# Zero matmuls on TensorE in the pauses of the first and the last batch of a gated cross-attention kernel

## The edit

A tile of zeros of 128 x 512 is set by GpSimd among the first constants. TensorE multiplies its first 128 columns with all 512 into bank 7, which no one reads before its next proper writer; this is done 2 times at the start, 3 times ahead of the transposes of the right-hand side in step 0, 2 times ahead of the feed-forward norm's transpose of batch 0, 2 times ahead of its logits, 3 times ahead of the last batch's first softmax transposes of the second attention, and 4 times ahead of the last batch's transpose of the int8 levels.

```diff
+        zeros = sb("zeros", [P, 512])
...
+        IDLE = bank[7]
...
         def settled(eng):
-            eng.wait_ge(pool_set, 13)
+            eng.wait_ge(pool_set, 14)
...
             g.memset(minus_half[:, :], -0.5).then_inc(pool_set, 1)
+            g.memset(zeros[:, :], 0.0).then_inc(pool_set, 1)
...
-            pool.wait_ge(pool_set, 8)
+            pool.wait_ge(pool_set, 9)
...
             settled(pe)
 
+            def idle_passes(n):
+
+                for i in range(n):
+                    t.matmul(IDLE[:, :], zeros[:, 0:P], zeros[:, :], start=True, stop=True)
+
+            def at_rest(b, first, n):
+
+                if type(b) is int and b == first:
+                    idle_passes(n)
+
+            idle_passes(2)
+
             def norm_t(b, par, N):
 
+                if N is FN:
+                    at_rest(b, 0, 2)
...
             def weights_t1(b, par, u):
 
+                if u == 0:
+                    at_rest(b, B - 1, 3)
...
             def logits(b, par):
+
+                at_rest(b, 0, 2)
...
             def q_t(b, par):
 
+                at_rest(b, B - 1, 4)
...
                 if type(s) is int and s == 0:
+                    idle_passes(3)
                     rhs_transposed()
```

More of the change, by code:

```diff
@@ L329, in later_constants @@
                 sp.dma_start(w_sb[:, 2 * ATT_W:NW], weights[:, 2 * ATT_W:NW]).then_inc(wf_in, 16)
-                sp.wait_ge(pool_set, 13)
+                sp.wait_ge(pool_set, 14)
                 sp.dma_start(b2_sb[0:NE, :], b2).then_inc(b2_in, 16)
```

## What the kernel has to compute

```python
# x: (16, 128, 256), ctx: (16, 128, 256), all float32
x = x + tanh(g_xattn[0]) * banded_attention(layernorm(x), ctx)   # 16 heads, window of 16 keys
x = x + tanh(g_ffn[0])   * moe(layernorm(x))                     # shared expert + top 2 of 8, hidden 128
x = x + tanh(g_xattn[1]) * full_attention(layernorm(x), ctx)     # 16 heads, relative bias, mask
x = x + tanh(g_ffn[1])   * int8_matmul(layernorm(x), rhs)        # rows quantised to int8 levels
```

## The kernel as it stood

| | |
|---|---|
| median of 3 runs | 473.48 us (472.13 to 474.61) |
| profiled execution | 472.06 us, span 470.1 us |
| TensorE matmul busy | 428.2 us (91%), 5240 instructions |
| TensorE weight loads busy | 381.4 us (81%) |
| ScalarE / GpSimd / VectorE busy | 73% / 68% / 63% |
| chain that ended last | TensorE 84%, ScalarE 4%, VectorE 3%, DMA 3%, GpSimd 2% |

### One profiled run, no edit

One profiled execution on the slowest core, in us unless ns is written; L12 is line 12 of the kernel. 1 busy time (PEld: TensorE's weight loads), 2 busy tenths in 40 slices (PEclk: granted clock), 3 DMA queues, 4 the chain that ended last, 5 costly groups with the idle time before them and its releaser, 6 DMA issues.

```text
span 470.1 us, 13242 instructions
## 1 busy us (share of the span) xinstructions
PE 428.2 (91%) x5240; PEld 381.4 (81%) x5240; DVE 294.6 (63%) x798; ACT 345.4 (73%) x817; POOL 319.2 (68%) x517
## 2 busy tenths in 40 slices
PE   1476999999999999999999999999999999999851
PEld 0456889899998998989998989989899999988530
DVE  1234548494957667584949485775758493968552
ACT  5254568787878788697868787887879687777676
POOL 4026468595958687786959586877869595878441
PEclk9867999999999999999999999999999999999986
DMA  7711001010202010111102020101111020100000
GB/s 261 310 29 37 18 22 33 23 31 1 56 1 64 1 41 27 30 35 29 37 3 65 1 64 3 51 15 35 30 30 38 3 63 4 48 13 1 13 0 22
DMA packets 20431, 18.71 MB, mean 40 GB/s; under 512 B 5513, under 2 KB 19474, under 8 KB 19986
## 3 DMA queue, kind: packets, MB, share of 16 engines
q1 hardware_dynamic: 20370, 17.88, 12.4%
HBM read 12.70 MB, written 2.10 MB: 31 GB/s over the span
## 4 chain that ended last, share of the span: by engine, by line
PE 84%; ACT 4%; DVE 3%; DMA 3%; POOL 2%; SPq 1%; issue 1%; ACTq 0%; POOLq 0%; DVEq 0%
PE bank L1134 14%; PE bank L1139 13%; PE bank L990 11%; PE bank L1106 6%; PE bank L1065 6%; PE bank L1000 6%; PE bank L1039 5%; PE bank L1013 4%; PE bank L1055 4%; PE bank L1079 3%; PE bank L1026 3%; DMA x<-in_x_dram 3%; PE bank L1147 2%; PE bank L975 2%; PE bank L1114 2%; PE bank L1097 1%
## 5 line engine op out<-in xcount | busy, mean ns | idle before, releaser
L443 POOL TENSOR_TENSOR bm<-rel_sb,mask_neg 128x512 f32<-128x512 f32 x64 | 81.1, 1289 | 0.0
L1134 PEld LDWEIGHTS bank<-f_xt,w_sb 128*128 128x128 f32 x576 | 68.5, 196 | 6.0 <-issue 5.7
L1134 PE MATMUL bank<-f_xt,w_sb 128*128 128x128 f32 x576 | 72.0, 282 | 0.4 <-DVE a_t L772 0.4
L1139 PE MATMUL bank<-w_sb,h 128*128 128x256 f32 x288 | 67.4, 379 | 0.0
L457 POOL TENSOR_TENSOR a_t<-a_t,a_nm 128x512 f32<-128x512 f32 x64 | 65.3, 1041 | 1.4 <-DVE a_nm L797 1.2
L1139 PEld LDWEIGHTS bank<-w_sb,h 128*128 128x128 f32 x288 | 53.4, 190 | 6.6
L876 DVE SCALAR_TENSOR_TENSOR acc<-bank,cf,acc 128x256 f32<-128x256 f32 x112 | 53.9, 481 | 4.8 <-PE bank L1139 0.7
L650 ACT ACTIVATE h<-bank,col 128x128 f32<-128x128 f32 x144 | 39.7, 354 | 23.0 <-PE bank L1134 23.0
L791 DVE TENSOR_TENSOR a_t<-bank,bm 128x512 f32<-128x512 f32 x64 | 42.4, 684 | 5.0 <-PE bank L1055 4.8
L1000 PE MATMUL bank<-w_sb,a_ctx 128*128 128x256 f32 x128 | 34.9, 396 | 10.4 <-DMA w_sb<-in_weights_dram 10.4
L797 DVE TENSOR_REDUCE a_nm<-a_t 128x4 f32<-128x512 f32 x64 | 41.9, 676 | 0.0
(11 more groups left out here) (136 smaller groups left out, 991.3 us busy)
## 6 DMA issues: line engine op xcount, KB each, us to landing
a_ctx<-in_ctxT_dram SPq DMA_DIRECT2D x32, 128.0 KB, 2.3
a_vb<-a_v SPq DMA_DIRECT2D x96, 25.5 KB, 1.9
w_sb<-in_weights_dram SPq DMA_DIRECT2D x1, 2304.0 KB, 11.6
x<-in_x_dram SPq DMA_DIRECT2D x16, 128.0 KB, 2.2
out_dram<-y SPq DMA_DIRECT2D x16, 128.0 KB, 2.2
w_sb<-in_weights_dram SPq DMA_DIRECT2D x2, 512.0 KB, 6.7
rel_sb<-in_rel_dram SPq DMA_DIRECT2D x1, 1024.0 KB, 12.3
w_sb<-in_weights_dram SPq DMA_DIRECT2D x1, 1024.0 KB, 14.5
```

The costliest lines, as they stand in the source:

```text
L443: g.tensor_tensor(bm[:, UH * u:UH * (u + 1), :], rel_sb[:, UH * u:UH * (u + 1), :], mask_neg[:, None, :].to_broadcast([P, UH, S]), ALU.add ...
L1134: n = t.matmul(o, wslice(off, k, 0, HID, HID), FN.xt[:, k, :], start=(k == 0), stop=(k == KC - 1))
L1139: return t.matmul(home[:, half_ * D:(half_ + 1) * D], h[par][:, e, :], wslice(2 * ATT_W + W1_W, e, 0, D, D), start=first, stop=True)
```

## On the chip

Run time stayed within half a per cent, down by 0.46%.

| | before | after |
|---|---|---|
| median of 20 runs each, taken together | 473.07 us (471.51 to 474.91) | 471.26 us (468.36 to 473.24) |
| ratio after / before | | 0.9954, 95% interval 0.9938 to 0.9970 |
| profiled execution, span | 472.06 us, 470.1 us | 470.7 us, 468.8 us |
| TensorE matmul instructions | 5240 | 5272 |

The ratio is 2.2 us of 473 (1.4 to 2.9); the two medians lie 1.8 us apart. The forecast was 470.9 us, 2.6 us faster.

The account below looks back on a forecast made before the run. The prediction took TensorE as the bound in the loop and one batch's dependences at the ends. Feed-forward 2.2, tail 0.3 and 0.1 us sum to 2.6 us, so 473.5 - 2.6 = 470.9 us, range 468.4 to 473.4.

Parts of the forecast that it names:

- the three cases named: Whole kernel: faster by over 0.5%, chance 0.50; within 0.5%, chance 0.41; slower by over 0.5%, chance 0.09.
- a gain made while the pipeline fills is kept: In the loop, 48 us to 440 us, TensorE is the bound, so time gained before it stays gained.
- the feed-forward's term: Batch 0's feed-forward, half clock from 41 to 48 us: 1.5 + 1.0 - 0.3 = 2.2 us net gain.
- The overrun of 0.3 us: Batch 0's feed-forward: two passes overrun each pause by 0.1 and 0.3 us; only the second, on the chain, is paid.
- the passes at the start give nothing: First two passes and three before the right-hand side's transposes lie in DMA waits; batch 0's attention counted as no gain.
- The tail's term: Last batch: 0.3 us from three passes in a 3.4 us pause, 0.1 us from the last four in a 5.88 us pause.
- the transposes wait for ScalarE: Tail, behind the three passes: the transposes that speed up wait for ScalarE's evictions, so only 0.3 us is gained.
- The way to the other side: Clock already low at batch 0's four passes: each takes 1.9 us, overruns its pause, nothing regained; about 477.5 us.

## Review

### Why the prediction was right, and where its terms were off

The change made the kernel 2.2 us faster (ratio 0.9954, interval 0.9938 to 0.9970; 471.26 against 473.07 us), where 2.6 us was forecast. That is 0.46%: the likeliest of the three cases named, faster by over 0.5%, was just missed, though the interval reaches it. The main cause is that four zero passes in two pauses of batch 0's feed-forward kept TensorE at full clock there: from the logits to the gates' transpose the traces show 8.62 us before and 6.19 us after. With these four passes alone the kernel was 1.7 us faster (0.7 to 2.7), and its trace has 6.20 us there; with all passes but these four it was 0.9 us faster (0 to 1.9), and its trace has 8.80 us there, at half clock again. The intervals of the times overlap; the traces carry the argument, and all four with these passes kept full clock there while all four without fell to half.

- That a gain made while the pipeline fills is kept: it held. From batch 0's gates' transpose to the last batch's norm transpose it took 390.84 us before and 390.86 after, so the 2.43 us arrived whole at the last batch. It isn't certain in every execution: with the four passes alone, the profiled one lost 2.0 us in the loop (392.8 us) to a fall of the clock at 65.2 us.
- The size of the feed-forward's term, forecast as 2.2 us net (1.5 for the hidden matmuls, 1.0 for logits and scores, less 0.3 for passes that overrun their pause): measured 2.43 us in the trace, of which logits and scores gave 1.06 (start of the logits to start of the hidden matmuls, 3.28 to 2.22 us) and the hidden matmuls 1.37 (from there to the gates' transpose, 5.34 to 3.97 us). The hidden matmuls' own time fell by 1.70 us (5.51 to 3.81), more than forecast, as the mean of 0.125 us for one had slow rows in it; a new wait of 0.16 us for VectorE's gates took some of it back. The overrun of 0.3 us did not come, and the forecast's own figures (two passes of 0.94 us in a pause of 1.68) make it 0.2: a pair of passes took 1.88 us, and the logits start 2.09 us after the norm's transpose with and without them. In the times the four passes were worth less than in the trace: 1.7 us alone and 1.3 us as the difference that leaving them out made.
- That the passes at the start give nothing: right in the measured time, and the clock did fall ahead of 23.7 us, as the forecast allowed, but the picture was too simple. The five passes alone changed nothing that was measured (ratio 0.9996, 0.9977 to 1.0014). In the trace of the whole change, however, the stretch from batch 0's first scores to its logits grew from 17.33 to 18.62 us: the half clock lay at 23.1 to 33.3 us instead of 20.6 to 30.8, over the weighted values (2.42 us, not 1.91) and a projection (1.90 us, not 1.13). The forecast had left out that a fall which is only put off can cost. How much of it the passes cause isn't settled: without them, in the kernel that keeps the other eleven, the half clock came at 22.7 us and the stretch took 18.0 us, and that kernel's ratio of 0.9941 (0.9917 to 0.9964) overlaps that of the whole.
- The tail's term, forecast as 0.4 us: the last batch's seven passes alone measured 0.9 us (0 to 1.9), and the traces have 0.4 to 1.0 us where the clock stays full until the last pause. In the trace of the whole change it fell at 456.6 us instead, the last output projection took 1.80 us and not 1.13, and from the first softmax transposes to the end nothing was won (20.68 us, 20.47 before). That the transposes wait for ScalarE held: after the three passes each group of them still waited 0.3 to 0.7 us for its rows. The 5.9 us behind the last output projection, before and after, are work of VectorE, GpSimd and ScalarE.
- The way to the other side, passes at half clock that overrun their pauses by 4 us, was not seen: in every trace with the feed-forward's passes a pair took 1.88 us.

So the total came near the forecast in part by luck: in the trace the feed-forward gave 0.2 us more than forecast, while the stretch behind batch 0's first scores and the tail gave 1.6 us back, which stood in no term. The single terms, 2.4 in the feed-forward and at most 1.0 in the tail, add up to more than the 2.2 us measured. That falls of the clock elsewhere take the rest is likely and not shown; what the record shows is that time goes with the mean granted clock: of the changed kernel's 20 executions, the three with 0.972 to 0.976 took 473.0 to 473.2 us and the four with 0.984 or more took 468.4 to 470.6 us.

The kernel before and three others (with the last batch's passes alone, the feed-forward's alone, and both) have the same TensorE program up to 18 us, and their clocks fell 3.1, 2.9, 2.7 and 1.5 us ahead of the first scores. The Trainium skill, in TensorE: Matmul & The Clock Gate, section What's actually happening, calls the chip's watch on activity "free-running", not restarted by a kernel, so that the moment of a change differs between runs; these four traces agree that the moment differs, and the spread of 468.4 to 473.2 us over the changed kernel's 20 runs is in keeping with it, though only one of them was profiled.

### What to carry to other kernels

Fill a pause of TensorE with zero passes where the work right behind it is dense matmul on the critical path and the pause can be filled to its end; here two pauses of 1.7 us cost nothing to fill and gave back 2.4 us in the trace, and 1.3 to 1.9 us in the times. Ahead of work that is a chain through other engines, passes gave nothing here: filling nearly the whole wait ahead of the first scores gave full-clock scores and no gain, as the half clock came 5 us later over denser work. Look at what it will lie on next. Judge such a change over many executions and look at the mean clock of each, since the clock falls at other moments from one to the next.

### What the runs showed of the hardware

- TensorE's clock fell with hardly an idle moment ahead of it. With the feed-forward's passes alone it went to half at about 65.2 us; in the ten microseconds before, the only pauses were of 0.25 and 0.62 us, the second followed by matmuls of 8 columns and small ones of 32 x 32 weights. In the other seven traces the same instructions kept the full clock. The section What's actually happening of the Trainium skill's page TensorE: Matmul & The Clock Gate puts the lower clock down to idleness; this trace does not bear that out, and the measurement decides.
- The granted clock of the profile's first microseconds can't be trusted: before the change it stands at 1.00 from the start, while the first projection's four instructions took 2.04 us at 10.4 us, against 1.13 us for the same four at full clock later on. With two zero passes ahead of them they took 1.13 us in two traces and 2.08 in a third, in which the clock on record stands at 1.00 up to 23.3 us. It made no difference to when the first scores could start, as VectorE had the second batch's rows at 21.1 to 22.2 us in all eight traces.
- A zero pass of 512 columns in float32 took 0.94 us at full clock (1.88 us a pair) and, the first pair of the program, 1.9 us each (3.75 us for two).
